# A graph kernel in which VectorE sums the comparison with label two by partition, with new priorities for the scheduler

### What does this kernel compute?

```python
x = jax.random.normal(..., (16, 512, 256), jnp.float32)
adj = (jax.random.uniform(..., (16, 512, 512)) < _pij).astype(jnp.int32)

def _L0_gnn_ref(adj, relative_pos, hid, Wd, ...):
    labels = jnp.arange(1, D + 1, dtype=adj.dtype)          # D = 4
    mask = (adj[None] == labels[:, None, None, None]).astype(dt)
    weight = mask / (jnp.sum(mask, axis=-1, keepdims=True) + EPS)
    agg = jnp.einsum('dbmn,bnh->bmdh', weight, hid).reshape(hid.shape[0], hid.shape[1], D * H)
    out = jax.nn.relu(_linear(agg, Wd, bd))
    ...                                                     # gates r, z, n; layer norm

x = _L0_gnn_ref(adj, adj, x, ...)   # gated message layer
x = _L1_gnn_ref(x, adj, ...)        # two attention layers, one head
x = _L2_gnn_ref(x, adj, ...)        # one attention layer, one head
x = _L3_gnn_ref(x, adj, ...)        # one attention layer, 8 heads
```

### What was edited?

The comparison `>= 2` on VectorE now has an accumulator output: it adds its 2048 results in each partition into one column of a new tile, `above_by_partition` (128 x 2, fp32). Step `high` on TensorE is one fp32 matmul with the fp32 ones as weights and that column as data, in place of four bf16 matmuls of 512 columns. ScalarE copies one element of the bank in place of summing 512. The bf16 ones and their memset are gone. In the scheduler's model `high` costs 0.15 in place of 0.928 us on TensorE and 0.25 in place of 0.5 us on ScalarE, a group of transposes (`TURN`) 0.44 in place of 0.4 us, and `label` on VectorE keeps its 1.75 us. Nearly all entries of the priority tables `FIRST` and `HOLD` are new, and so the order of the steps on each engine and the places of the filler matmuls are new too; two lines of each table stand for the rest below.

```diff
@@ -75,7 +75,7 @@
 BEFORE = {"1a": "0", "1b": "1a", "2": "1b", "3": "2"}
 LN = [[0, 1], [2], [3], [4], [5], [6], [7], [8], [9]]
 LN_US = (0.27, 0.08, 0.08, 0.08, 0.08, 0.16, 0.08, 0.16, 0.08, 0.08)
-MM, MM_HALF, TURN = 0.232, 0.119, 0.4
+MM, MM_HALF, TURN = 0.232, 0.119, 0.44
...
@@ -125,9 +125,9 @@
     add("Pool", ("adj", b), 0.9, old("DVE", ("S", ("3", o, HEADS - 1), NT - 1)), lag=6.0)
     add("DVE", ("label", b), 1.75, ("Pool", ("lab", b)), used)
     add("PE", ("cnt", b), 4 * MM, ("DVE", ("label", b)))
-    add("PE", ("high", b), 4 * MM, ("DVE", ("label", b)))
+    add("PE", ("high", b), 0.15, ("DVE", ("label", b)))
     add("ACT", ("cnt", b), 0.5, ("PE", ("cnt", b)))
-    add("ACT", ("high", b), 0.5, ("PE", ("high", b)))
+    add("ACT", ("high", b), 0.25, ("PE", ("high", b)))
     for n in range(NT):
         add("DVE", ("rc", b, n), 0.81, ("ACT", ("cnt", b)))
     add("ACT", ("x", b), 0.94, ("SP", ("x", b)))
@@ -430,38 +430,38 @@
 
 
 FIRST = {
-    "Pool": {"T3": -940, "adj": -540, "affine0": -600, "affine1a": 1570, "affine1b": -980, "affine2": 2310,
-            "affine3": 380, "lab": 1860, "xT": -90, "z": 820},
-    "DVE": {"S1a": 800, "S1b": -820, "S2": 370, "S3": 240, "T1a": 1160, "T1b": -530, "T2": 2100, "T3": 800, "agg": 2050,
...
+    "Pool": {"T3": -10, "adj": 410, "affine0": -1250, "affine1a": 2450, "affine1b": 150, "affine2": 1600,
+            "affine3": -1070, "lab": 1880, "xT": 3030, "z": 350},
...
 HOLD = {
-    "DVE": {"S1a": 0.3, "S2": 0.2, "T2": 0.8, "bias": 0.3, "in": 0.1, "k1b": 0.2, "label": 0.8, "labels": 0.5,
...
+    "Pool": {"T3": 0.2, "adj": 0.5, "affine0": 0.1, "affine1a": 0.2, "affine2": 0.5, "lab": 0.8, "xT": 0.1, "z": 0.3},
+    "PE": {"S1a": 0.1, "S1b": 0.8, "S2": 0.2, "T1a": 0.2, "T1b": 0.2, "T2": 0.3, "cnt": 0.2, "hn": 0.5, "ht": 0.1,
...
@@ -537,7 +537,6 @@
         bc = new("bias_columns", [P, NBIAS], F32)
         ident = new("identity", [P, P], F32)
         ones = new("ones", [P, P], F32R)
-        ones_b = new("ones_bf16", [P, P], BF16)
 
 
         probs = new("probs", [P, RING, N], F32)
@@ -610,6 +609,7 @@
         shift = new("ln_shift", [P, SLOTS, NT], F32)
         std = new("ln_std", [P, SLOTS, NT], F32)
         n_above = new("n_above", [1, SLOTS], F32)
+        tally = new("above_by_partition", [P, SLOTS], F32)
         assert at[0] <= nc.sbuf_usable_end, (at[0], nc.sbuf_usable_end)
 
         raw = sb("weights_raw", [P, RAW], F32, (q_at[0] - 28 * kb))[0]
@@ -698,7 +698,6 @@
                 pool.wait_ge(id0, 1)
                 nc.gpsimd.affine_select(out=ident[:], in_=ident[:], compare_op=ALU.not_equal, fill=1.0, base=0,
                                         pattern=[[-1, P]], channel_multiplier=1).then_inc(id0, 1)
-                nc.gpsimd.memset(ones_b[:], 1.0).then_inc(id1, 1)
                 pool.wait_ge(id1, 1)
                 pool.wait_ge(b_in, 16)
                 for n, beta in enumerate(("b0", "b1a", "b1b")):
@@ -1079,8 +1078,7 @@
                     elif kind == "high":
                         s = slot(k[1])
                         act.wait_ge(g_ready.sem, g_ready.at(k))
-                        nc.scalar.activation(gbank(k)[0:1, :], gbank(k)[0:1, :], ACT.Copy, accum_out=n_above[:, s:s + 1])\
-                            .then_inc(told.sem, 1)
+                        nc.scalar.copy(n_above[:, s:s + 1], gbank(k)[0:1, 0:1]).then_inc(told.sem, 1)
                     elif kind == "agg":
                         act.wait_ge(full.sem, full.at(k))
                         nc.scalar.copy(parts(k)[0], flt[slot(k[1])][:, k[2], :]).then_inc(hi.sem, 1)
@@ -1256,7 +1254,8 @@
                             dve.wait_ge(g_ready.sem, g_ready.at(("ov", b - SLOTS, LAST, 1)))
                         dve.wait_ge(lab_in[s], 16 * uses(b))
                         nc.vector.tensor_scalar(mask[s][:], labT[s][:], 1.0, None, ALU.is_equal).then_inc(labelled.sem, 1)
-                        nc.vector.tensor_scalar(above[s][:], labT[s][:], 2.0, None, ALU.is_ge).then_inc(compared.sem, 1)
+                        nc.vector.tensor_scalar(above[s][:], labT[s][:], 2.0, 0.0, ALU.is_ge, ALU.add,
+                                                accum_out=tally[:, s:s + 1]).then_inc(compared.sem, 1)
                     elif kind == "rc":
 
                         c = rc[slot(k[1])][:, k[2] * P:(k[2] + 1) * P]
@@ -1506,7 +1505,7 @@
                     elif kind == "high":
                         s = slot(k[1])
                         pe.wait_ge(compared.sem, compared.at(("label", k[1])))
-                        mm = run(ps, [(ones_b[:], above[s][:, nt, :], None) for nt in range(NT)])
+                        mm = nc.tensor.matmul(ps[:, 0:1], f32(ones[:]), tally[:, s:s + 1], start=True, stop=True)
                     elif kind == "agg":
                         pe.wait_ge(x_hi.sem, x_hi.at(("x", b)))
                         mm = run(ps, neighbours(s, k[2], (x_lo.sem, x_lo.at(("x", b)))))
```

### What does the profiler show before the change?

How to read it: one execution, slowest core, us unless ns; L and a number is a source line. 1 busy time by engine, 2 the same in 40 slices (tenths; PEclk the granted TensorE clock), 3 DMA queues, 4 the chain that set the end, 5 groups by cost and what they waited for, 6 DMA issues and landing times.

```text
span 2378.4 us, 42968 instructions
## 1 busy us (share of the span) xinstructions
PE 2248.3 (95%) x14426; PEld 1955.2 (82%) x14441; DVE 1947.2 (82%) x5173; ACT 1588.4 (67%) x3507; POOL 661.7 (28%) x383
## 2 busy tenths in 40 slices
PE   4999999999999999999999999999999999999996
PEld 3888888888789887898888988888888888789885
DVE  5577888889788897888888888878888878888886
ACT  3446876468754798457874588645886469755696
POOL 1222223222322223232222232232222222332222
PEclk7999999999999999999999999999999999999999
DMA  6001322013210132001320013201222013110121
GB/s 195 1 1 28 65 58 48 1 34 83 45 37 1 36 88 57 19 2 47 81 61 10 14 47 80 49 10 28 51 69 52 1 28 85 46 40 1 34 52 41
DMA packets 76100, 102.63 MB, mean 43 GB/s; under 512 B 13793, under 2 KB 46561, under 8 KB 75489
## 3 DMA queue, kind: packets, MB, share of 16 engines
q1 hardware_dynamic: 58976, 82.91, 12.6%
q0 software_dynamic: 16896, 16.78, 4.8%
HBM read 57.69 MB, written 8.39 MB: 28 GB/s over the span
## 4 chain that ended last, share of the span: by engine, by line
PE 70%; DVE 16%; ACT 5%; issue 5%; POOL 1%; DMA 1%; POOLq 0%; DVEq 0%; ACTq 0%
PE group_bank L1438 47%; PE scores_bank L1438 10%; PE transposed_bank L1444 9%; DVE probs L1352 2%; PE group_bank L1553 2%; ACT probsT_high L1134 2%; PE group_bank L1444 1%; DVE probsT_low L1359 1%; DVE ln_stats L1178 1%; ACT probs L1126 1%; DVE one_over_count L1264 1%; DVE gate_r L1303 1%; PE group_bank L1521 1%; DVE ln_var L1204 1%; DVE x_nodes L1184 1%
## 5 line engine op out<-in xcount | busy, mean ns | idle before, releaser
L1126 ACT ACTIVATE probs<-probs,negated_row_max 128x512 f32<-128x512 f32 x704 | 512.1, 732 | 99.9 <-DVE negated_row_max L1352 96.5
L1352 DVE CUSTOM_DVE_ANT_0 probs<-scores_bank,mask_bias 128x512 f32<-128x512 f32 x704 | 471.4, 684 | 62.8 <-PE transposed_bank L1444 30.5
L1134 ACT CAST probsT_high<-transposed_bank 128x512 fp32r<-128x512 f32 x704 | 398.7, 592 | 113.7 <-PE transposed_bank L1444 108.1
L1359 DVE TENSOR_TENSOR probsT_low<-transposed_bank,probsT_high 128x512 fp32r<-128x512 f32 x576 | 382.3, 683 | 70.7 <-ACT probsT_high L1134 68.4
L1444 PE MATMUL transposed_bank<-identity,probs 128*128 128x128 f32 x2816 | 397.6, 275 | 9.4 <-ACT probs L1126 3.9
L1444 PEld LDWEIGHTS transposed_bank<-identity,probs 128*128 128x128 f32 x2816 | 321.6, 141 | 60.4 <-issue 19.2
L1059 POOL TENSOR_TENSOR x_nodes<-x_nodes,rows_replicated 128x1024 f32<-128x1024 f32 x80 | 192.0, 2401 | 620.3 <-PE group_bank L1553 486.4
L1048 POOL TENSOR_TENSOR probsT_low<-unsplit,probsT_high 128x512 fp32r<-128x512 f32 x128 | 164.9, 1289 | 708.7 <-ACT unsplit L1140 708.4
L1438 PE MATMUL group_bank<-xT_high,weights_low 128*128 128x512 f32 x512 | 210.7, 411 | 27.1 <-DVE xT_low L1338 25.9
L1438 PE MATMUL scores_bank<-stack_k,stack_q 96*128 96x512 f32 x512 | 199.7, 440 | 10.4 <-DVE negated_row_max L1352 8.0
L1120 ACT ACTIVATE q_high<-group_bank,bias_columns 128x512 fp32r<-128x512 f32 x160 | 111.0, 694 | 142.2 <-PE group_bank L1438 139.4
(11 more groups left out here) (181 smaller groups left out, 5226.3 us busy)
## 6 DMA issues: line engine op xcount, KB each, us to landing
x_unsplit<-in_x SPq DMA_DIRECT2D x16, 512.0 KB, 4.1
x_features<-in_xT SPq DMA_DIRECT2D x16, 512.0 KB, 4.8
labels_T<-in_adjT POOLq DMA_DIRECT2D x16, 512.0 KB, 5.9
mask_bias<-in_adj POOLq DMA_DIRECT2D x16, 512.0 KB, 5.9
stack_q<-q_high SPq DMA_DIRECT2D x128, 64.0 KB, 2.0
stack_k<-q_high SPq DMA_DIRECT2D x128, 64.0 KB, 2.0
stack_q<-xT_high SPq DMA_DIRECT2D x128, 64.0 KB, 2.0
stack_k<-xT_high SPq DMA_DIRECT2D x128, 64.0 KB, 2.0
```

What stands on the lines that cost most here:

```text
L1126: nc.scalar.activation(ring(k), ring(k), ACT.Exp, bias=nmax[:, shift_col(k)], scale=-1.0, accum_out=rsum[:, slot(u[1]), u[2], it:it + 1]). ...
L1134: a = nc.scalar.copy(pth[slot(u[1])][:, :, it * P:(it + 1) * P], turned(k).rearrange("p (j i) -> p j i", j=NT))
L1352: nc.vector.tensor_tensor_reduce(out=ring(k), in0=psS[:, n % 2, :], in1=mbias[slot(b)][:, it, :], scale=1.0, scalar=HIGHEST, op0=ALU.add, ...
L1359: nc.vector.tensor_sub(ptl[slot(u[1])][:, :, o], turned(k).rearrange("p (j i) -> p j i", j=NT), f32(pth[slot(u[1])][:, :, o])).then_inc(pt ...
```

### How long did it take before?

| what | value |
|---|---|
| time before, median of 3 (lowest to highest) | 2382.44 us (2377.75 to 2382.79) |
| the profiled execution's own time, and its span | 2380.18 us, 2378.4 us |
| mean granted TensorE clock | 0.984 |
| TensorE matmul busy | 2248.3 us (95%) |
| VectorE busy | 1947.2 us (82%) |
| ScalarE busy | 1588.4 us (67%) |
| GpSimd busy | 661.7 us (28%) |
| chain that ended last, by engine | TensorE 70%, VectorE 16%, ScalarE 5%, issue 5% |

### What did the forecast say?

The prediction took TensorE to bound the steady part, with VectorE on the chain between batches. From 2382.4 us, 11.4 gained on TensorE less 6 for VectorE, plus 4 for the new order, gave 2373 us, range 2354 to 2391.

### Faster or slower?

The edit cost 0.90% of the run time.

| kernel | time, median (lowest to highest) | against before |
|---|---|---|
| before | 2382.61 us (2377.75 to 2385.43) | |
| after | 2403.61 us (2401.81 to 2404.73) | ratio 1.0090, 95% interval 1.0072 to 1.0107 |

A forecast was written before the change was run, and what follows sets the result against it.

The forecast's parts named there:

- the four removed matmuls give TensorE 0.7 us a batch, 11.4 us of the time: TensorE, count of labels above 1: one fp32 one-column matmul replaces four of 512 columns, gaining 11.4 us over 16 batches.
- TensorE is busy 290 of 300 us, VectorE 251: Window 900 to 1200 us: TensorE bounds the steady part, busy 290.1 of 300 us; VectorE 251.0, leaving 49 us slack.
- Its 0.15 us for the new matmul: TensorE: one-column fp32 matmuls start one every 0.15 us, from 40 that started between 20.1 and 25.9 us.
- the sum would add 1.5 us a batch to VectorE: VectorE comparison that now also sums: up to 2.4 us against 0.69, estimated 1.5 us more a batch, 24 us in all.
- a quarter of it, 6 us, would be passed on: Between batches VectorE is on the chain, so a quarter of its added 24 us is charged: 6 us of time.
- a gain of 5 us: Sum of the instruction terms: 11.4 us gained on TensorE less 6 us charged for VectorE, about 5 us gained.
- the new order would give 4 us, either sign possible: New order of steps, fitting the shorter TensorE step and spreading the longer VectorE one: 4 us gained, the weakest term.
- The strongest other side, 2387 us by two thirds of the VectorE time coming back: Longer comparison delays reciprocals and row-maximum passes; two thirds of 24 us returns as TensorE waits, order gives nothing; slower 0.23.

### Why was the prediction wrong?

The forecast was 2373 us, faster, with a range up to 2391; the kernel took 2403.6 us. The main cause is that between two batches the time hangs on VectorE, and the kernel makes VectorE's two comparisons there last longer in two ways. The comparison with label two now sums (2.36 in place of 0.69 us, in every batch). And the new order of steps sets the comparisons of every second batch against GpSimd's two passes over x_nodes, and the engines wait for one another. Either alone costs as much as both together (median us; the kernel before was 2381.1 to 2382.6 beside each):

| | order of before | new order | new order, GpSimd held back until the comparisons are done |
|---|---|---|---|
| instructions of before | 2381.4 | 2403.0 | 2385.8 |
| new instructions | 2408.2 | 2403.6 | 2393.2 |
| one matmul of one column, and a comparison that does not sum | 2381.0 | 2398.1 | 2385.7 |

Taken out of the kernel after one by one, the overlap with GpSimd is the largest part by the medians. In ratios to the kernel before, of 21.4 us the overlap is 10.5 (1.0090 less 1.0046), the sum 7 (1.0046 less 1.0016), and what is left of the new order, with the shorter step on TensorE, 4 (1.0016). The 95% interval of each ratio is 2 to 4 us to either side, so a difference of two is uncertain by up to 6 us, and the shares hold only for this way of taking the parts out: with the overlap left in, leaving out the sum gave 5.5 us, and in the order of before it gave 27.2.

**That the four removed matmuls give TensorE 0.7 us a batch, 11.4 us of the time: this step failed.** In the order before, with one matmul of one column and a comparison that does not sum, the kernel took 2381.0 us against 2381.4. The matmuls lay in a stretch where VectorE is full: in the 12 us from the comparisons of a batch on, VectorE is busy 11.75 us and TensorE 11.10. TensorE's wait for q_low, which VectorE makes, rose from 1.4 to 6.0 us in all. The forecast read "TensorE is busy 290 of 300 us, VectorE 251" from a window that averages over both kinds of stretch, although it saw that the chain lies on VectorE between batches. The durations themselves were near, one of them by luck. Its 0.15 us for the new matmul came from 40 records early in the kernel, but the program issues 20 matmuls there, two records each, so the row says 0.30 us for one, at a granted clock that fell from 1.00 to 0.50 meanwhile. In the kernel after, at clock 1.00, one took 0.14 us.

**That the sum would add 1.5 us a batch to VectorE: right in size.** It added 1.67 us (2.36 for 0.69), 26.7 us in all.

**That a quarter of it, 6 us, would be passed on: this step failed too, in the order that the forecast argued from.** With the new instructions in the order of before the kernel took 2408.2 us, 27.2 us more than without the sum: all of it, since VectorE has next to no idle time in that stretch. These two steps alone turn a gain of 5 us into a loss of 27. In the new order the charge of 6 us is near what was measured, 5.5 with the overlap and 7.5 without, but that is luck: there VectorE would have stood behind GpSimd for part of that time anyway.

**That the new order would give 4 us, either sign possible: no such gain by itself.** With the instructions of before the new order took 2403.0 us, 21.6 us slower, and with GpSimd's passes held back as well 2385.8. In 7 batches the comparison with label one had grown from 1.23 to 2.15 us and the plain one with label two from 0.69 to 2.87, 21.7 us of VectorE ahead of q_low, for which TensorE's scores wait next. With the new instructions the new order was 4.6 us faster than the order of before (2403.6 against 2408.2). That is the size of the credit but not its reason: the new order carries its own loss, the overlap, and spares most of what the sum costs in the order of before. The scheduler keeps a set of VectorE steps from starting while GpSimd makes such a pass, `DVE_PORT = {"x", "more", "wd", "in", "z", "ht"}`; the comparisons (`label`) are not in it, and neither did it know of the sum (`label` kept its 1.75 us), so its model sees no cost in either.

That two engines can hold each other up like this is stated in the Trainium skill, "SBUF — State Buffer", section "SBUF: two separate sides": VectorE in a two-port mode, or with two SBUF inputs against a GpSimd instruction that reads SBUF, and GpSimd contend for one pair of ports, and whichever starts first has it for its whole instruction. The traces agree on each point they can show: GpSimd's pass had begun 1.3 us before the comparison with label one (label_mask), and label_mask ended 1.09 us after that pass did, which is nearly its whole duration alone (1.23 us); GpSimd's next pass then took 3.25 in place of 2.40 us; and the product of two SBUF tiles took 2.32 us beside a pass of GpSimd, and 0.42 alone.

**The strongest other side, 2387 us by two thirds of the VectorE time coming back: the right path for the order of before, too short.** All of it came back, and nothing of TensorE's 11.4 us stood against it.

What stays open: first, the last 4 us of the new order. With GpSimd held back its passes meet the product heads_nodes instead, which took 2.3 to 2.6 us in place of 0.42 in 7 batches, so a part of the overlap is still in them. TensorE's transposes wait 21.6 us for probsT_low where they waited 3.5, and its groups 34.3 us for xT_low where they waited 25.9; other waits are shorter. No run took these apart. Second, the clock: the kernel after ran at a mean of 0.980 and the kernel before at 0.984, which can be a part of the 21 us (an estimate stands in the last section). Moving the comparisons behind q_low in the new order gave 2402.6 us: the overlap went, but TensorE's count of label one, which stands ahead of the scores there, waited 19.5 us for them.

### What carries over to other kernels?

Price a saved or an added instruction from the stretch it lies in and not from a window that averages over a batch: here one engine was 95% busy over the span, and the 11 us saved on it lay in stretches of 12 us where another was full, and were worth nothing, while 27 us added to that other engine, busy 82% over the span, cost all of 27 in the order of before. When a schedule is made anew, look in it for pairs of steps on VectorE and GpSimd that the scheduler's model takes as independent; here one such pair cost 10 to 17 us, which one wait on GpSimd took back. And do not add the prices of two parts measured alone: 27 and 22 us gave 21 together.

### What did the runs show of the hardware?

- A comparison of 128x2048 bf16 takes 0.69 us on VectorE, and 2.28 us with the accumulator output, plus 0.08 us to read it: 3.3 times as long. With the sum it is not slowed by GpSimd: 2.27 us beside a pass of GpSimd, 2.28 without.
- The plain comparisons are slowed beside such a pass: 1.23 became 2.15 us, and 0.69 became 2.87. The wait is inside the recorded duration and not in the idle time before the instruction; the shortest and the middle one of the group don't show it, the longest does (1226/1228/2156 ns).
- The granted clock moved a little with the waits. In every pair of batches TensorE waits some 4 us for xT_low; in the 12 us window around that wait of one pair the clock was 0.72 in the kernel after and 0.86 in the kernel after with GpSimd held back (window, length, PE, PEld, DVE, ACT, POOL, clock, DMA):

```profile
1284.80:1296.80 12.00, 7.56 (x20) 5.50 (x19) 8.28 (x7) 2.10 (x3) 5.14 (x3) 0.72 0.00 0
```

```profile
1281.10:1293.10 12.00, 7.48 (x25) 5.48 (x25) 7.40 (x7) 2.09 (x4) 4.87 (x3) 0.86 0.00 0
```

  Not every pair differs. In windows of 20 us around this wait the clock was 0.83 in all 7 pairs of the kernel after, 0.83 in 4 and 0.91 in 3 with GpSimd held back, and 0.83 in one and 0.91 in 6 in the kernel before.

  Over the span the means are 0.980, 0.982 and 0.984, so TensorE stood at 1.2 GHz for 96, 86 and 76 us (2401.9 x 0.020 x 2, 2391.6 x 0.018 x 2 and 2378.4 x 0.016 x 2). If it worked at half the rate through all of the 10 us between the first two, that is 5 us of time at most, a part of the 10.4 us between these two kernels; by the same count it is 10 us at most of the 21 us between after and before. The executions of the kernel before lie lower where their clock was higher (2386.1 us at 0.981, 2378.5 at 0.985, 2379.7 at 0.987), some 1.4 us for each 0.001 over 39 of them; by that estimate the clock is 5 to 6 us of the 21. No run isolates it.
